# Convolution and self-attention on Trainium2: four of GpSimd's eight tile additions per block done by accumulating DMAs

## What was changed

In blocks 8 to 12 GpSimd adds four tiles (units 1, 8, 13, 18) instead of eight. Units 4, 7, 11 and 16 are summed in acc_even by four DMAs issued by GpSimd: the first copies, the other three accumulate, each waiting for the one before. After finishing the block before, GpSimd adds acc_even to acc_pool. VectorE still adds 16 tiles, but partly others.

```diff
-    return [1, 4, 7, 10, 13, 16, 19, 21] if a < LAST else [1, 3, 6, 8, 11, 13, 16, 19]
+    return [1, 8, 13, 18] if a < LAST else [1, 3, 6, 8, 11, 13, 16, 19]
+
+
+def dma_units(a):
+
+    return [4, 7, 11, 16] if in_quarters(a) and a < LAST else []
...
 def dve_units(a):
-    return [m for m in range(FULL) if m not in pool_units(a)]
+    return [m for m in range(FULL) if m not in pool_units(a) + dma_units(a)]
...
+            for m in dma_units(a):
+                n += 16
+                self.dma[a, m] = n
+            p += len(dma_units(a)) > 0
+            self.merged[a] = p
 
     def of(self, a, m):
+        if (a, m) in self.dma:
+            return "dma_sums", self.dma[a, m]
         return ("pool_sums", self.pool[a, m]) if (a, m) in self.pool else ("dve_sums", self.dve[a, m])
...
             def add_pool_sum(a, to):
 
                 acc = mem.acc_ps[:, :, 0:BP]
-                dve.wait_ge(s["pool_sums"], SUMS.pool[a, pool_units(a)[-1]])
+                dve.wait_ge(s["pool_sums"], SUMS.merged[a])
...
+            def add_by_dma(a, m):
+
+                tile = mem.p[:, (a * FULL + m) % SLOTS, :, :]
+                pool.wait_ge(s["exp_done"], a * UNITS + m + 1)
+                if m == dma_units(a)[0]:
+                    pool.wait_ge(s["pool_sums"], SUMS.merged[a - 1])
+                    pool.dma_start(mem.acc_even[:, :, :], tile).then_inc(s["dma_sums"], 16)
+                    return
+                pool.wait_ge(s["dma_sums"], SUMS.dma[a, m] - 16)
+                pool.dma_start(mem.acc_even[:, :, :], tile, accum_op=ALU.add).then_inc(s["dma_sums"], 16)
+
+            def merge(a):
+
+                pool.wait_ge(s["pool_sums"], SUMS.merged[a] - 1)
+                pool.wait_ge(s["dma_sums"], SUMS.dma[a, dma_units(a)[-1]])
+                pool.tensor_tensor(mem.acc_pool[:, :, :], mem.acc_pool[:, :, :], mem.acc_even[:, :, :], ALU.add)\
+                    .then_inc(s["pool_sums"], 1)
...
+                if dma_units(a):
+                    for m in sorted(mine + dma_units(a)):
+                        if m in mine:
+                            add_up(a, m)
+                        else:
+                            add_by_dma(a, m)
+                    finish(a - 1)
+                    merge(a)
+                    continue
```

More of the change, by code:

```diff
@@ L162, in __init__ @@
         self.begin, self.dve, self.pool, self.joined, self.total = {}, {}, {}, {}, {}
-        d = p = 0
+        self.dma, self.merged = {}, {}
+        d = p = n = 0
         for a in range(ALL):
@@ L372, in attention @@
                        "parts rest stacked turned features_kept left_kept sample_kept h_kept "
-                       "sampled max_read shifted g_turned queries_kept queries_sent features_sent scores_done exp_done pv_done dve_sums pool_sums o_copied den_done "
+                       "sampled max_read shifted g_turned queries_kept queries_sent features_sent scores_done exp_done pv_done dve_sums pool_sums dma_sums o_copied den_done "
                        "den_folded den_summed den_out den_in rden_out rden_in inverted o_summed scaled out_made summed checked half_scaled half_made judged counted extra_done extra_kept out_stored_0 out_stored_1")
```

## The program it belongs to

```python
def _L0_conv_ref(x, kernel):            # 3x3 depthwise, centre tap masked, plus x
    k = kernel * mask
    out = conv_general_dilated(x, k[:, :, None, :], (1, 1), 'SAME', feature_group_count=64)
    return out + x

def _L1_conv_ref(x, kernel_f, kernel_g, kernel_h, gamma):
    xf = x.reshape(B, N, C)             # 32 images, N = 56*56 = 3136, C = 64
    f, g, h = xf @ kernel_f, xf @ kernel_g, xf @ kernel_h    # 8, 8 and 64 columns
    s = jnp.einsum('bnd,bmd->bnm', g, f)
    beta = softmax(s, axis=-1)
    o = jnp.einsum('bnm,bmc->bnc', beta, h)
    return gamma * o + x

x = _L0_conv_ref(x, L0_conv_kernel)
x = _L1_conv_ref(x, L1_conv_kernel_f, L1_conv_kernel_g, L1_conv_kernel_h, L1_conv_gamma)
```

## The kernel as it stood

| | |
|---|---|
| time, median of 3 | 459.2 us (457.73 to 459.44) |
| profiled execution | 458.08 us, span of its slowest core 456.0 us |
| spans of the 8 cores | 446.9 to 456.0 us, granted clock 0.977 to 0.991 |
| TensorE busy | 425.1 us (93%) |
| VectorE busy | 380.0 us (83%) |
| ScalarE busy | 346.6 us (76%) |
| GpSimd busy | 333.3 us (73%) |
| GpSimd's additions into acc_pool (L1207) | 121.6 us in 57, and 29.3 us in 13 |
| DMA | 14.08 MB, mean 31 GB/s |
| chain that ended last, by engine | PE 74%, DVE 9%, issue 5%, ACT 5%, POOL 3% |

### Profiler output for the unedited kernel

The page is one execution under the profiler, slowest core; times in us unless marked ns, Lnnn a source line. Parts: engine busy times, 40 slices in busy tenths (PEclk is TensorE's granted clock), DMA queues, the critical chain, the costliest instruction groups (busy, mean ns, idle before and its releaser), DMA issues.

```text
span 456.0 us, 8997 instructions; the slowest of 8 cores (446.9 to 456.0 us)
## 1 busy us (share of the span) xinstructions
PE 425.1 (93%) x3244; PEld 158.6 (35%) x3244; DVE 380.0 (83%) x503; ACT 346.6 (76%) x453; POOL 333.3 (73%) x259
## 2 busy tenths in 40 slices
PE   7797989979999999999999999999999999999991
PEld 3434343322333223323333233343433434343430
DVE  5947866999989799997999988689797979789883
ACT  4667747747776777776877777798989989898972
POOL 3866899798695897977979635176685757677882
PEclk9989979989999999999999999999999999999996
DMA  7300000002011021110110202101011111002101
GB/s 181 140 1 2 1 0 1 4 2 72 5 41 34 3 51 26 31 44 5 41 35 9 64 6 50 26 2 52 7 32 25 32 25 31 26 4 44 18 19 42
DMA packets 35409, 14.08 MB, mean 31 GB/s; under 512 B 30624, under 2 KB 35104, under 8 KB 35232
## 3 DMA queue, kind: packets, MB, share of 16 engines
q1 hardware_dynamic: 35360, 13.46, 12.5%
HBM read 6.92 MB, written 3.54 MB: 23 GB/s over the span
## 4 chain that ended last, share of the span: by engine, by line
PE 74%; DVE 9%; issue 5%; ACT 5%; POOL 3%; DMA 1%; SPq 1%; DVEq 0%; ACTq 0%; POOLq 0%
PE turn_ps L634 26%; PE turn_ps L627 24%; PE s_ps L597 8%; PE s_ps L590 6%; DVE acc_ps L1073 3%; PE turn_ps L619 3%; ACT p L777 2%; PE acc_ps L499 2%; POOL y L1192 2%; DMA x<-in_x 1%; PE turn_ps L518 1%; DVE y L936 1%; DVE stack L949 1%; POOL tap_out L1187 1%; DVE acc_ps L1040 1%
## 5 line engine op out<-in xcount | busy, mean ns | idle before, releaser
L777 ACT ACTIVATE p<-s_ps 128x896 f32<-128x896 f32 x336 | 297.5, 917 | 63.5 <-PE s_ps L597 53.9
L1073 DVE TENSOR_TENSOR acc_ps<-acc_ps,p 128x896 f32<-128x896 f32 x202 | 221.9, 1099 | 20.1 <-ACT p L777 3.6
L634 PE MATMUL turn_ps<-p,h 128*64 128x448 f32 x768 | 171.2, 561 | 0.0
L1207 POOL TENSOR_TENSOR acc_pool<-acc_pool,p 128x896 f32<-128x896 f32 x57 | 121.6, 2134 | 28.1 <-ACT p L777 26.7
L627 PE MATMUL turn_ps<-p,h 64*64 64x448 f32 x1152 | 133.4, 537 | 4.9 <-ACT o L790 4.4
L1192 POOL TENSOR_TENSOR y<-y,tap_out 128x448 f32<-128x448 f32 x70 | 86.2, 1231 | 13.5 <-ACT tap_out L803 7.3
L1207 POOL TENSOR_TENSOR acc_pool<-p 128x896 f32<-128x896 f32 x13 | 29.3, 2254 | 60.1 <-ACT p L777 60.1
L634 PEld LDWEIGHTS turn_ps<-p,h 128*64 128x64 f32 x768 | 45.8, 137 | 72.3 <-issue 71.2
L597 PE MATMUL s_ps<-fg 51*128 51x448 bf16 x384 | 58.7, 360 | 3.2 <-ACT p L777 2.4
L627 PEld LDWEIGHTS turn_ps<-p,h 64*64 64x64 f32 x1152 | 40.6, 134 | 43.9 <-issue 28.4
L590 PE MATMUL s_ps<-fg 51*64 51x448 bf16 x576 | 52.2, 353 | 0.0
(11 more groups left out here) (109 smaller groups left out, 291.0 us busy)
## 6 DMA issues: line engine op xcount, KB each, us to landing
rden<-rden_hop SPq DMA_DIRECT2D x26, 112.0 KB, 2.8
out<-out_block SPq DMA_DIRECT2D x13, 224.0 KB, 2.0
x<-in_x SPq DMA_DIRECT2D x1, 1682.0 KB, 11.3
x<-in_x SPq DMA_DIRECT2D x6, 232.0 KB, 6.2
fg<-stack SPq DMA_TRANSPOSE x52, 2.4
den_terms<-left_hop SPq DMA_DIRECT2D x26, 3.5 KB, 2.1
x<-in_x SPq DMA_DIRECT2D x1, 290.0 KB, 3.3
out<-out_block SPq DMA_DIRECT2D x2, 112.0 KB, 1.7
```

What stands on the lines that cost most here:

```text
L634: mm = pe.matmul(mem.o_of(a)[ch, 0:BP], mem.h[:, q, m, ch], mem.p[:, (a * FULL + m) % SLOTS, i, :], start=(m == 0), stop=False)
L777: act.activation(mem.p[:, n % SLOTS, :, :], mem.s_ps[:, u % 2, :, 0:BP], ACT.Exp)\
L1073: dve.tensor_tensor(to, before, tile, ALU.add).then_inc(s["dve_sums"], 1)
L1207: pool.tensor_tensor(mem.acc_pool[:, :, :], before, tile, ALU.add).then_inc(s["pool_sums"], 1)
```

## On the chip

Slower: a run takes 1.6% more time than it did.

The change makes the kernel slower: ratio to the kernel before 1.0158 (95% interval 1.0117 to 1.0199), about 7.2 us. Comparable executions took 464.38, 464.52 and 465.74 us, against 457.27 to 459.44 us before. In some executions, whatever the kernel, one die (cores 0 to 3 or 4 to 7) runs slower than the other; such executions (here 483.17 and 484.90 us) and the cores of such a die are left out of every comparison. The forecast's likeliest case, no change, did not come.

What follows compares the result with a forecast made beforehand. The prediction took TensorE to bound the stretch, so relieving GpSimd gains 0 and the DMA chain costs 0; with perhaps 0.2 us a block of collisions, 459.2 + 1 = 460 us, range 457 to 481.

Steps and rivals of the forecast that it cites:

- likeliest case: Whole kernel: no change, 460.0 us predicted; within 0.5% of the time before was given 0.48.
- What bounds the stretch: In the changed blocks TensorE, busy 28.25 of 30.00 us, sets the pace; relieving GpSimd (19.46) gains 0.
- The length of a DMA: For GpSimd's chained 448 KB DMAs: copy 2.6 us, accumulation perhaps 3.8; with 1 us of issue 3.6 and 4.8.
- the sum: Timing of the DMA chain: ends at 375.5, 380.3, 385.1 and 389.9 us; net -0 +0 us, plus collisions.
- The start of the chain: First DMA of the block's chain: starts once unit 4 is done, near 371.9 us.
- Each before its slot is wanted: Ten slots of p: each chained DMA ends in time; units 17 and 21 want slots near 384.0 and 387.7 us.
- Perhaps 0.2 us a block of collisions: Blocks with the new DMAs: allowance for collisions, perhaps 0.2 us a block, entered as 1 us on 459.2.
- The last sum and VectorE's join: End of a block: GpSimd's last sum (2.1 us) ready near 393.6 us, before VectorE's join at 394.32 us.
- The strongest way to the other side: Unit 21's slot: at 8 us an accumulation, the third ends 3.8 us late; five blocks cost some 20 us, 480 us.
- The slower outcome: Whole kernel: the change makes it slower, given 0.45; the range reached up to 481 us.

## Afterwards

### Why the prediction missed its likeliest case

**The cause of the measured slowdown is the bytes of the accumulating DMAs: 9.18 MB in blocks 8 to 12, 448 KB each.** With the same DMAs in the same order on 16 of 128 partitions, the kernel took 1.0003 times the time before (0.9970 to 1.0035), against 1.0158 with whole tiles. (Fewer bytes were also fewer packets, 640 for 2560.) The bytes act in three ways that all end in TensorE waiting, and which of them is seen depends on which comes first:

- They slow the transfers of the other queue. SyncE stores the inverses and then transposes the queries of the next block, in order; on the slowest core of the changed kernel the 3.5 KB store took a median of 4.3 us and the transposes 4.5 us, against 1.4 and 2.7 before, and TensorE waited 5.1 us for the queries; on the other cores it waited 0.2 to 3.4 us. This part by itself, the same volume moved beside the unchanged kernel with no tile of p hanging on it, cost 0.62% (0.22 to 1.03). There the medians hardly moved (stores 1.7 to 2.1 us, transposes 2.7 to 3.2), and single transposes came late.
- They hold up GpSimd, which issues a DMA only when the one before has landed. Its second tile is unit 8, and the addition of units 1 and 8 frees the slot that the exponential of unit 11 wants. That exponential waited 5.9 us in five blocks. With an eighth of the bytes it is 3.1 us on the same core, about 0.5 us in four of the five blocks, which does not reach TensorE.
- They hold their own tiles. With both waits above removed, by unit 3 as the second tile and the queries sent first, the exponential of unit 21 waited up to 1.6 us for the DMA of unit 11 and the kernel was still 0.71% slower (0.46 to 0.96).

They do not add up. Unit 3 alone left 0.58% (0.28 to 0.88), the queries sent first alone 0.52% (0.09 to 0.95), both together 0.71%: three values whose intervals overlap. Part of the reason stands in the traces: with unit 3 as the second tile the exponential of unit 21 waits on every core (2.0 to 4.8 us), where in the changed kernel it never did. That it waits because ScalarE, no longer held at unit 11, comes to unit 21 sooner is only argued. The shares can be estimated from the block lengths. Where the wait for a slot is the only one, a block is longer by that wait less some 0.5 us (2.33 us of wait and 1.81 us in block 8 of the slowest core, 0.69 and 0.18 in block 10). By this estimate, with 5.9 us of such waits in five blocks, the slot of unit 1 made 3.4 of that core's 10.3 us, and the late queries with the lower clock behind them the other 6.9; over the eight cores it is about half each, 3.3 and 3.4 of 6.7 us.

Point by point:

- **What bounds the stretch.** The prediction said TensorE sets the pace and relieving GpSimd gains nothing. It held: GpSimd was busy 16.6 us less, and with the DMAs cut to an eighth of the bytes, unit 3 as the second tile and the queries sent first, the blocks took 128.55 to 128.58 us, the 128.58 of before. A gain of 0 was right.
- **The length of a DMA.** The prediction took 2.6 us to landing for the copy and 3.8 for an accumulation, plus an estimated 1 us of issue, so 3.6 and 4.8 us in the chain. The chain of the slowest core shows one copy and the three accumulations behind it:

```profile
350.77 2.81 DMA acc_even<-p
...
354.12 5.87 DMA acc_even<-p
...
360.53 4.85 DMA acc_even<-p
365.91 5.44 DMA acc_even<-p
```

  These times run from the start of the issue, so the 0.60 and 0.87 us of the issue instructions are in them. The copy was nearly right. An accumulation took 4.85 to 5.87 us here (4.2 to 6.0, median 4.8, in the five blocks of this core), and the next DMA was issued some 0.5 us after it had landed, so a step of the chain was 5.4 and 6.4 us here instead of 4.8. The third DMA landed 13.5 to 14.6 us after the first was issued, where the sum had 13.2, and the fourth 19.2 to 20.6 us where it had 18.0. The start of the chain was read 0.4 us too early (before the change the addition of units 1 and 4 in block 11 begins at 372.27 us, not 371.9), and two of the four additions of 2.09 to 2.53 us stand in the rows; neither changes the forecast. The Trainium skill, "DMA: Bandwidth & Descriptors", in its anatomy of one DMA issued by GpSimd, fits 2.0 us plus bytes over 436 thousand per us. As an estimate that is 3.05 us for 448 KB; the trace agrees for the copy (2.81 us) but not for the accumulations.
- **"Each before its slot is wanted."** This is the step that failed. It looked only at the slots of the tiles that the DMAs sum, units 4, 7, 11 and 16. It did not ask what became of unit 1, whose partner moved from unit 4 to unit 8 behind a DMA issue. In the changed kernel that was the slot ScalarE waited for, in every one of the five blocks and up to 2.4 us, and never that of a DMA's tile on any core.
- **"Perhaps 0.2 us a block of collisions."** This is the term that was mis-sized most. The 448 KB DMAs and SyncE's small transfers ran at the same time; in the worst block TensorE waited 2.98 us for the queries, its clock then fell, and the block was 4.75 us longer. The sum used no row on the transposes or on the return of the inverses, and not the fact that SyncE issues them in order and that TensorE starts the next block with them. The Trainium skill, "DMA: Bandwidth & Descriptors", section "SWDGE vs HWDGE vs iDMA", says that a DMA engine takes turns between the queues fed by GpSimd and those of the other kind. The slower small transfers agree with it, and no run here separates that from other causes of their slowness.
- **The last sum and VectorE's join.** The prediction had GpSimd's last sum of a block ready 0.7 us before VectorE joins it. It came late instead: VectorE waited for it in three or four of the five blocks, 3.3 to 7.6 us in all. This miss cost nothing. With unit 3 as the second tile VectorE waited 3.6 to 3.8 us in block 12 on all cores, and the block took 25.78 or 25.79 us, the 25.78 of before.
- **The strongest way to the other side.** It named a real mechanism, unit 21 waiting for the DMA of unit 11, at 8 us an accumulation and 20 us in all. Only where unit 1's slot was mended did that wait appear, up to 1.6 us with the queries sent first as well, and at most 3.68 us with unit 3 alone, where one DMA took 8.3 us. The measured loss was a third of the price given.
- **The slower outcome had 0.45.** The range to 481 us was wide because only an 8 us accumulation stood behind it; 464 to 466 us lay inside it. That it did is luck: the width was given for unit 21's wait, which was absent from the changed kernel, and not for the two waits that made it slower.

### What to carry to other kernels

A DMA that takes over work of an engine with time to spare costs bytes. Here its price was read at the other transfers that run in that stretch and at who waited for them, not at the engine that was relieved. When tiles are dealt out anew, walk through every slot of the ring, also of the tiles that stay with the same engine: a pair added in one instruction frees its first tile only when its second exists and the queue ahead is clear. To tell traffic from order, keep every instruction and cut the bytes.

### What the runs showed of the hardware that was not expected

- An accumulating DMA of 448 KB within SBUF took 4.2 to 6.0 us from issue to landing on the slowest core (median 4.8 of 15) where the plain copy took 2.8 to 4.4 us (median 2.9 of 5). With 56 KB the median of copies and accumulations together was 3.0 us, against 4.5 us.
- Beside such DMAs a 3.5 KB store took a median of 4.3 us instead of 1.4 us on the slowest core, and DMA transposes 4.5 us instead of 2.7 us. On the eight cores the medians were 2.1 to 4.3 instead of 1.4 to 1.8 us, and 3.9 to 4.5 instead of 2.6 to 4.1 us.
- Waits of ScalarE for a slot lengthened a block only by what they had over some 0.5 us, and a wait of VectorE of up to 3.8 us at a block's end lengthened nothing.
- One gap of 2.98 us in TensorE was followed by 5 us at a granted clock of 0.66 and a block 4.75 us longer.
